# Tile 0 loaded in three batches, tiles 0 and 1 with their layers in pairs, and layer 0 as six products and a rest

## The edit

Layer 0 covers the 39 * 40 / 2 unordered pairs of fields by shifted copies, three shifts to a tile of 117 rows. Before, these were seven products of two copies of 1024 columns. Now they are six such products, with seven more rows each in two of them, and a rest (LEFT): 64 rows, whose two banks of 512 columns lie on the two halves of the partitions, so that one VectorE product is 128x512 and its two matmuls have 64 rows each. Tile 0 is transposed, written and loaded in three batches of fields while the gather goes on, and x(0,1) is loaded into the room of t_tiles half 1 and of s_tiles 3 and 4. Tiles 0 and 1 run layer 0 of both halves, then layer 1 of both halves; x(1,1) and x(2,1) are loaded into the same room. The accumulator of layer 0 is doubled, and the transposes' one has half its size. ScalarE issues the writes of y in the paired part. The rest of the tiles keep the old order.

```diff
-SHIFT_BASE_STEP = [(9, 1), (24, 1), (18, 2), (24, 3), (4, 3)]
+SHIFT_BASE_STEP = [(0, 1), (3, 1), (6, 1), (0, 0), (17, 0)]
-X_ORDER = (0, 2, 1, 3, 4)
+X_ORDER = (3, 0, 1, 2, 4)
+LEFT = (NX, NX)
+LEFT_SHIFTS = (18, 19)
+LEFT_ROWS = 32
+HALF = P // NBANK
+ROWS0 = P0 + SPARE
+SPARE_RIGHT, SPARE_LEFT = 4, 3
+BATCHES = ((0, 2), (2, 4), (4, 5))
-UNITS0 = [[(0, 2)], [(0, 3), (1, 3), (2, 3)], [(0, 4), (1, 4), (2, 4)]]
+UNITS0 = [[LEFT], [(0, 3), (1, 3), (2, 3)], [(0, 4), (1, 4), (2, 4)]]
+PAIRED = 2
...
+        left_tiles = sb("left_tiles", [P, 2, BANK])
+        spare_head, spare_right = t_tiles[:, 1], s_tiles[:, SPARE_RIGHT]
+        spare_lefts = s_tiles[:, SPARE_LEFT, :].rearrange("p (a c) -> p a c", c=BANK)
-        ps_x = ps("ps_x", [P, HALVES * COLS])
-        ps_0 = ps("ps_0", [P, COLS])
+        ps_x = ps("ps_x", [P, COLS])
+        ps_0 = [ps(f"ps_0{h}", [P, COLS]) for h in range(HALVES)]
...
+            def load_first_x(n, h):
+                head, right, lefts = (x_tiles, x_tiles[:, NX - 1, :], left_tiles) if h == 0 else \
+                    (spare_head, spare_right, spare_lefts)
+                sp.wait_ge(first_written[n], 16 * FIRST_WRITES[n])
+                for side in range(2):
+                    for q in range(NBANK):
+                        for run in LEFT_RUNS[side][n]:
...
+                for j in X_ORDER:
+                    tile = right if j == NX - 1 else head[:, j, :]
+                    for run in X_RUNS[j][n]:
+                        sp.dma_start(tile[run[0] * GROUPS:run[1] * GROUPS, :], first_x_view(h, j, run))\
+                            .then_inc(first_x[h][j], 16)
...
+            def load_paired_x(i):
+                sp.wait_ge(units_formed, before(i, L0_PAIRED).units)
+                sp.wait_ge(x_written, (i + 1) * (16 * X_WRITES))
...
+                for j in X_ORDER:
+                    tile = spare_right if j == NX - 1 else spare_head[:, j, :]
+                    sp.dma_start(tile[0:P0, :], x_view(i + 1, 1, j)).then_inc(first_x[1][j], 16)
...
-            write_x(0)
-            load_x(0, 0)
-            load_s(0, 0)
-            load_x(0, 1, C0.units)
-            write_y(0, 0)
-            load_t(0, 0)
-            write_y(0, 1)
-            load_t(0, 1)
+            write_first_x(0)
+            load_first_x(0, 0)
+            load_first_x(0, 1)
+            write_first_x(1)
+            load_first_x(1, 0)
+            write_first_x(2)
+            load_first_x(2, 0)
+            load_first_x(1, 1)
+            load_first_x(2, 1)
+            load_s(0, 0, S_BEGIN, None)
+            def paired_tile(i):
+                spare_free = before(i, L1_EVEN).units
+                load_t(i, 0)
+                load_s(i, 0, S_END, spare_free)
+                load_t(i, 1)
+                load_s(i, 1, S_BEGIN, spare_free + S_BEGIN[1])
+                load_s(i, 1, S_END, spare_free + S_END[1])
+                write_x(i + 1)
+                load_x(i + 1, 0, spare_free)
+                load_s(i + 1, 0, S_BEGIN, before(i, L1_PAIRED).units + S_BEGIN[1])
+                load_paired_x(i)
...
+            def left_part(acc, slot, first):
+                weights = w0_sb[:, PLAIN0.index(LEFT), :]
+                for q in range(NBANK):
+                    rows = slice(q * HALF, (q + 1) * HALF)
+                    mm = nc.tensor.matmul(acc[:, q * BANK:(q + 1) * BANK], weights[rows], unit_ring[rows, slot, 0, :],
+                                          start=first, stop=False)
+                mm.then_inc(plains_used, 1)
...
+            def form_left(slot, lefts):
+                nc.vector.tensor_tensor(unit_ring[:, slot, 0, :], lefts[:, 0, :], lefts[:, 1, :],
+                                        ALU.mult).then_inc(units_formed, 1)
...
             layer0(0, PROLOGUE, 0, 0, previous=())
-            layer0(0, L0_ODD, 0, 1, previous=STEPS0)
-            layer1(0, L1_EVEN, 0, sums_of(None, 0), previous=STEPS0 + STEPS0)
-            layer0(0, L0_EVEN, 1, 0)
-            layer1(0, L1_ODD, 1, joins_of(0))
+            for i in range(PAIRED):
+                layer0(i, L0_ODD, i, 1, previous=STEPS0 if i == 0 else STEPS1 + STEPS0)
+                layer1(i, L1_EVEN, 0, sums_of(i - 1 if i > 0 else None, i), previous=STEPS0 + STEPS0)
+                layer1(i, L1_PAIRED, 1, joins_of(i), previous=STEPS1)
+                layer0(i, L0_PAIRED, i + 1, 0)
```

More of the change, by code:

```diff
@@ L64, with batch_of, runs_by_batch, count_runs @@
 X_WRITES = 3
+BATCHES = ((0, 2), (2, 4), (4, 5))
+PER_PIECE = P // D
+BATCH_FIELDS = [(lo * PER_PIECE, min(hi * PER_PIECE, F)) for lo, hi in BATCHES]
+FIRST_WRITES = [1 + (lo < AGAIN) for lo, _ in BATCHES]
+def batch_of(row):
+    return next(n for n, (lo, hi) in enumerate(BATCH_FIELDS) if lo <= row % F < hi)
+def runs_by_batch(needed):
+    latest = [max(batch_of(row) for row in rows) for rows in needed]
+    runs = [[] for _ in BATCHES]
+    begin = 0
+    for r in range(1, len(latest) + 1):
+        if r == len(latest) or latest[r] != latest[begin]:
+            runs[latest[begin]].append((begin, r))
+            begin = r
+    return runs
+X_RUNS = [runs_by_batch([[r + base + step * g for g in range(GROUPS)] for r in range(F)])
+          for base, step in SHIFT_BASE_STEP]
+SPARE_RUNS = {j: runs_by_batch([[f + r] for r in range(SPARE)]) for j, f in SPARE_FROM.items()}
+LEFT_RUNS = [runs_by_batch([[r + shift for shift in shifts] for r in range(LEFT_ROWS)])
+             for shifts in ((0,), LEFT_SHIFTS)]
+def count_runs(runs):
+    return sum(len(run) for run in runs)
+FIRST_LANDED = [16 * (count_runs(X_RUNS[j]) + (count_runs(SPARE_RUNS[j]) if j in SPARE_FROM else 0))
+                for j in range(NX)]
+FIRST_LEFT_LANDED = 16 * NBANK * sum(count_runs(runs) for runs in LEFT_RUNS)
 RY, RX, UY, VX = 4, 5, 16, 8
-UNITS0 = [[(0, 2)], [(0, 3), (1, 3), (2, 3)], [(0, 4), (1, 4), (2, 4)]]
+UNITS0 = [[LEFT], [(0, 3), (1, 3), (2, 3)], [(0, 4), (1, 4), (2, 4)]]
 UNITS1 = [[(0, j), (1, j), (2, j)] for j in range(RY)] + [[(3, j), (4, j)] for j in range(RY)]
@@ L75 @@
 S_FREE = ((1, 0, 2), NBANK * 4), ((4, 3), NBANK * 8)
+S_BEGIN, S_END = S_FREE
 def steps_of(units, split_at):
@@ L151 @@
 PER_TILE = plus(C0, C0, C1, C1)
+L1_PAIRED = plus(C0, C0, C1)
+L0_PAIRED = plus(C0, C0, C1, C1)
+PAIRED = 2
 assert PER_TILE.units % NUNIT == 0 and C0.splits == 0 and C1.splits == len(SPLIT_AT)
@@ L255, in interaction_kernel @@
         gathered = [sem(f"gathered{n}") for n in range(EMBS)]
+        first_gathered = [sem(f"first_gathered{n}") for n in range(len(BATCHES))]
+        first_transposed = sem("first_transposed")
+        first_staged = sem("first_staged")
+        first_written = [sem(f"first_written{n}") for n in range(len(BATCHES))]
+        first_x = [[sem(f"first_x{h}_{j}") for j in range(NX)] for h in range(HALVES)]
+        first_left = [sem(f"first_left{h}") for h in range(HALVES)]
         gather_begun = sem("gather_begun")
@@ L311, in x_view, with spare_view, left_view, first_x_view @@
                            [[D * P, F], [step * D * P, GROUPS], [1, COLS]])
+        def spare_view(i, h, j):
+            rows = x_dram[i]
+            return bass.AP(rows.tensor, rows.offset + SPARE_FROM[j] * (D * P) + h * COLS,
+                           [[D * P, SPARE], [1, COLS]])
+        def left_view(i, h, side, q):
+            rows = x_dram[i]
+            shift, apart = ((0, 0), (LEFT_SHIFTS[0], LEFT_SHIFTS[1] - LEFT_SHIFTS[0]))[side]
+            return bass.AP(rows.tensor, rows.offset + shift * (D * P) + h * COLS + q * BANK,
+                           [[D * P, LEFT_ROWS], [apart * D * P, len(LEFT_SHIFTS)], [1, BANK]])
+        def first_x_view(h, j, run):
+            base, step = SHIFT_BASE_STEP[j]
+            rows = x_dram[0]
+            return bass.AP(rows.tensor, rows.offset + (base + run[0]) * (D * P) + h * COLS,
+                           [[D * P, run[1] - run[0]], [step * D * P, GROUPS], [1, COLS]])
+        def first_spare_view(h, j, run):
+            rows = x_dram[0]
+            return bass.AP(rows.tensor, rows.offset + (SPARE_FROM[j] + run[0]) * (D * P) + h * COLS,
+                           [[D * P, run[1] - run[0]], [1, COLS]])
+        def first_left_view(h, side, q, run):
+            rows = x_dram[0]
+            shift, apart = ((0, 0), (LEFT_SHIFTS[0], LEFT_SHIFTS[1] - LEFT_SHIFTS[0]))[side]
+            return bass.AP(rows.tensor, rows.offset + (shift + run[0]) * (D * P) + h * COLS + q * BANK,
+                           [[D * P, run[1] - run[0]], [apart * D * P, len(LEFT_SHIFTS)], [1, BANK]])
         def s_view(i, h, k):
@@ L328, in _, with write_first_x, to @@
                 sp.dma_start(dst[:], src).then_inc(consts_in, 16)
-            sp.wait_ge(feat_zeroed, 1)
+            sp.wait_ge(feat_zeroed, 3)
             sp.dma_start(feat_b[0:D, :], dense_t).then_inc(dense_in, 16)
+            def write_first_x(n):
+                lo, hi = BATCHES[n]
+                lines = LAST_PIECE if hi == PIECES else P
+                def to(line, count):
```

(199 more changed lines are left out.)

95 lines of the change are left out of this document (69 added, 26 removed).

## The computation

```python
e = jnp.stack([tbl_0[ids[:, 0]], ..., tbl_38[ids[:, 38]]], axis=1)      # x: 2048 x 39 x 16
def _cin_layer(h, h0, W, b):
    z = jnp.einsum('bhd,bmd->bhmd', h, h0)
    z = z.reshape(z.shape[0], -1, z.shape[-1])
    y = jnp.einsum('oc,bcd->bod', W, z) + b[None, :, None]
    return jax.nn.relu(y)
y0 = _cin_layer(x, x, W0, b0)                          # 39 * 39 pairs to 128
next_hidden, direct0 = (y0[:, :64, :], y0[:, 64:, :])
direct1 = _cin_layer(next_hidden, x, W1, b1)           # 64 * 39 pairs to 128
z = jnp.sum(jnp.concatenate([direct0, direct1], axis=1), axis=-1)
h = jnp.concatenate([z, dense_ctx], axis=1)
h = jnp.maximum(h @ W_top1 + b_top1, 0.0)
h = jnp.maximum(h @ W_top2 + b_top2, 0.0)
y = h @ W_top3
```

## The kernel as it stood

| | before |
|---|---|
| median of three runs | 1536.02 us |
| the profiled execution's own time | 1536.87 us |
| its span in the trace | 1534.9 us |
| TensorE (PE) busy | 1445.9 us, 94% |
| VectorE (DVE) busy | 1409.7 us, 92% |
| GpSimd (POOL) busy | 1035.8 us, 67% |
| ScalarE (ACT) busy | 546.1 us, 36% |
| moved by DMA | 254.53 MB, mean 166 GB/s |
| granted TensorE clock, mean | 0.997 |

### Its profile

How to read it: one execution, slowest core, us unless ns; L and a number is a source line. 1 busy time by engine, 2 the same in 40 slices (tenths; PEclk the granted TensorE clock), 3 DMA queues, 4 the chain that set the end, 5 groups by cost and what they waited for, 6 DMA issues and landing times.

```text
span 1534.9 us, 14836 instructions
## 1 busy us (share of the span) xinstructions
PE 1445.9 (94%) x4384; PEld 818.7 (53%) x4384; DVE 1409.7 (92%) x1006; ACT 546.1 (36%) x452; POOL 1035.8 (67%) x643
## 2 busy tenths in 40 slices
PE   0189999999999999999999999999999999999999
PEld 0035555555555555555555555555555555555557
DVE  1068999999999999999999999999999999999972
ACT  0022434334333343334233343333233333343346
POOL 7788888888888886798888888885988860000000
PEclk9989999999999999999999999999999999999999
DMA  2478877777777877667768877676667776564500
GB/s 68 107 182 208 196 184 183 184 176 181 184 169 185 195 184 180 176 172 178 183 171 193 191 185 185 157 185 189 173 171 197 183 182 187 161 178 117 151 0 1
DMA packets 105999, 254.53 MB, mean 166 GB/s; under 512 B 19169, under 2 KB 47697, under 8 KB 105962
## 3 DMA queue, kind: packets, MB, share of 16 engines
q1 hardware_dynamic: 85530, 248.83, 62.6%
q0 software_dynamic: 20448, 5.45, 4.5%
HBM read 236.50 MB, written 17.70 MB: 166 GB/s over the span
## 4 chain that ended last, share of the span: by engine, by line
DVE 44%; PE 26%; issue 20%; DMA 5%; POOL 2%; DVEq 1%; SPq 1%; ACT 0%; POOLq 0%; ACTq 0%
DVE unit_ring L778 31%; PE ps L449 16%; DVE low_ring L817 11%; PE ps L459 7%; DMA s_tiles<-x_rows 3%; POOL emb L418 2%; DVE feat_a L862 2%; DMA x_tiles<-x_rows 2%; DVE direct_sums L855 1%; DMA y_rows<-hidden 1%; PE ps L557 0%; PE ps L559 0%; PE ps L558 0%; DVEq L796 0%; PE ps_x L559 0%
## 5 line engine op out<-in xcount | busy, mean ns | idle before, releaser
L418 POOL DMA_INDIRECT emb<-in_tbl,ids_ring x624 | 1026.6, 1645 | 190.1 <-issue 190.1
L449 PE MATMUL ps<-unit_ring,w_sb 128*128 128x512 f32 (+1 forms) x2176 | 986.4, 597 | 27.4 <-DVE unit_ring L778 25.2
L778 DVE TENSOR_TENSOR unit_ring<-s_tiles,t_tiles 128x1024 f32<-128x1024 f32 (+1 forms) x512 | 740.2, 1489 | 0.9 <-DMA s_tiles<-x_rows 0.2
L449 PEld LDWEIGHTS ps<-unit_ring,w_sb 128*128 128x128 f32 (+1 forms) x2176 | 411.7, 191 | 457.6 <-issue 413.2
L637 ACT ACTIVATE high_ring<-unit_ring 128x1536 fp32r<-128x1536 f32 (+1 forms) x256 | 323.8, 1271 | 554.0 <-DVE unit_ring L778 549.3
L817 DVE TENSOR_TENSOR low_ring<-unit_ring,high_ring 128x1536 fp32r<-128x1536 f32 (+1 forms) x256 | 381.4, 1490 | 6.3 <-ACT high_ring L637 6.3
L459 PE MATMUL ps<-high_ring,w_high 128*128 128x512 f32 x640 | 353.7, 553 | 3.6 <-DVE low_ring L817 3.6
L778 DVE TENSOR_TENSOR unit_ring<-x_tiles 117x1536 f32<-117x1536 f32 (+1 forms) x160 | 253.0, 1650 | 70.3 <-DMA x_tiles<-x_rows 70.3
L459 PE MATMUL ps<-low_ring,w_high 128*128 128x512 f32 x640 | 251.9, 394 | 0.0
L459 PE MATMUL ps<-high_ring,w_low 128*128 128x512 f32 x640 | 249.2, 389 | 0.0
L459 PEld LDWEIGHTS ps<-high_ring,w_high 128*128 128x128 f32 x640 | 120.6, 188 | 82.1 <-issue 57.2
(11 more groups left out here) (39 smaller groups left out, 196.8 us busy)
## 6 DMA issues: line engine op xcount, KB each, us to landing
s_tiles<-x_rows SPq DMA_DIRECT2D x160, 512.0 KB, 9.8
x_tiles<-x_rows SPq DMA_DIRECT2D x160, 468.0 KB
t_tiles<-y_rows SPq DMA_DIRECT2D x128, 512.0 KB, 8.1
emb<-in_tbl,ids_ring POOLq DMA_INDIRECT x624
x_rows<-x_stage SPq DMA_DIRECT2D x32, 256.0 KB, 2.4
y_rows<-hidden SPq DMA_DIRECT2D x32, 256.0 KB, 6.7
x_tiles<-in_wt SPq DMA_DIRECT2D x2, 512.0 KB, 7.5
x_rows<-x_stage SPq DMA_DIRECT2D x16, 56.0 KB, 2.0
```

What stands on the lines that cost most here:

```text
L418: nc.gpsimd.indirect_dma_start(out=emb[i % EMBS][:, f * D:(f + 1) * D], out_offset=None, in_=tables[f], in_offset=bass.IndirectOffsetOnAxi ...
L449: mm = nc.tensor.matmul(acc[:, q * BANK:(q + 1) * BANK], weights[:, order.index(pair), :], unit_ring[0:rows, slot, n * len(banks) + at, :] ...
L778: nc.vector.tensor_tensor(out[:, 0:len(unit) * len(banks), :], operand(left, [a for a, _ in unit]), operand(right, [b for _, b in unit]), ...
```

## A guess before measuring

VectorE was taken to bound the kernel from about 103 us, TensorE nearly as full. Product 9, start 13, pairs minus 10 and gap 5 gave 17 us gained, so 1519 us, range 1502 to 1533.

## On the chip

Slower: a run takes 1.7% more time than it did.

The changed kernel takes 1562.84 us (median of four runs, 1560.16 to 1566.87) against 1535.76 us; the ratio is 1.0171, with a 95% interval of 1.0156 to 1.0186. The profiled execution took 1560.16 us, its span is 1558.4 us, 23.5 us longer than before.

What follows compares the result with a forecast made beforehand.

Steps and rivals of the forecast that it cites:

- The narrower product: Layer 0 of each tile: half-wide product, two 64-row matmuls on separate array halves; 9 us gained over 15 tiles.
- two cases: Narrow matmuls side by side: period falls 0.9 us, 13 us gained; one after the other: about 0.2, 3 us.
- The start: Rows written and loaded during the gather: layer 0 at 63 to 66 us, layer 1 at 90, 13 us gained.
- The pairs: Loads of x(1,1) and x(2,1) take about 12 us, 7 covered: VectorE idles 5 us twice, minus 10.
- The gap near 120 us: VectorE's wait of 4.8 us near 120 us goes: 5 us gained.
- a way to end slower: Matmuls in sequence 3, start 8, gap 5, paired loads minus 30: 1550 us; chance of slower 0.10.

## Afterwards

### Why the prediction of a faster kernel was wrong

The main cause of the measured outcome is the pairing of tiles 0 and 1: with the pairs alone taken out of the changed kernel it took 1520.59 us, 15 us less than before the change, and with them 1562.84 us. The pairs cost 42 us, and the rest of the change gains 15.

- **The narrower product, counted as 9 us.** The mechanism was right, the size too small: the repeated tile went from 86.67 to 85.69 us, 15 us over the kernel. The 9 lay between two cases, 13 if the narrow matmuls run side by side and 3 if one after the other. The four records of a half's two narrow matmuls take 1.06 us, where four wide ones take 1.72, and that was enough for TensorE to keep the pace of VectorE. The forecast had counted only two records a half for the wide ones, 0.86 us. The Trainium skill (TensorE: Matmul & The Clock Gate, "Part 3: Packing small matmuls — row/col tiling") says that matmuls placed on different row tiles of the array run concurrently; the trace agrees in part, with 1.6 times the speed of wide ones, not twice.

- **The start, counted as 13 us.** It gave 4.8: layer 1 began at 98.6 us, where the forecast had 90 and the kernel before 103.4. Layer 0 did begin at 65.7, within the forecast 63 to 66, but its wide products began at 70.6, only 4.4 us earlier than before, and were all formed at 77.4. The step that failed is the way from there to layer 1. It goes through TensorE, the write of y (the hidden half) and the load of t(0,0), and takes 21 us here as before (81.8 to 103.4). The write alone takes 7.3 us until SyncE can issue the load (7.2 before):

```profile
86.72 0.57 ACTq L876 DMA_DIRECT2D y_rows<-hidden  x1
...
94.06 2.46 SPq L543 DMA_DIRECT2D t_tiles<-y_rows  x4
```

The forecast put layer 1 just 3 us behind the last products of both halves, at 87; these were formed at 92, and VectorE then waited 6.6 us for t(0,0). Loading x(0,0) and x(0,1) whole after the gather instead of in batches, with no pairs, moved the begin of layer 1 by just 3.7 us.

- **The pairs, counted as 5 us of waiting each.** This is the step that turned the sign. VectorE waited 10.9 and 13.8 us for x(1,1) and x(2,1), which can be loaded only when layer 1 has left their room, with 7 us of work to cover the load. The forecast took 12 us for the load, from x(0,0), which had no other load ahead of it. That was one of its transfers, followed from 62.63 us to its landing; from its first issue to its first wide product x(0,0) took 15.1 us in the kernel before:

```profile
59.88 4.95 SPq L352 DMA_DIRECT2D x_tiles<-x_rows  x5
...
75.00 6.76 DVE L778 TENSOR_TENSOR unit_ring<-x_tiles 117x1536 f32<-117x1536 f32 x4 [5.19 <-DMA x_tiles<-x_rows]
```

Counted the same way, the paired loads took 20 and 23 us, with x(i+1,0) and s(i+1,0) ahead of them in the queues. With x(i+1,0) loaded earlier they took 15 and 18, and the kernel 1555.6 us. So the load was taken 3 us too short by the way of counting, and 5 more were the queue ahead of it; why x(2,1) takes 3 us more than x(1,1) stays open.

- **What the forecast did not name: the wait on s behind the pairs.** In the first tile of the old order, tile 2, VectorE waited 10.9 us for s(2,1), where the kernel before waited 0.2 at the same place of its first tile. SyncE issues its loads in one fixed order:

```profile
332.32 0.59 SPq L537 DMA_DIRECT2D y_rows<-hidden  x1
...
341.46 2.52 SPq L543 DMA_DIRECT2D t_tiles<-y_rows  x4
344.02 3.17 SPq L532 DMA_DIRECT2D s_tiles<-x_rows  x5
```

There s(2,1) stands behind x(3,0) and t(2,1), whose y was still being written, and is issued at 344.0 us, 6 us before VectorE needs it. The wait was 8.5 us, one tile earlier, with tile 0 alone paired, and 3.1 with no pair. The order as its cause is read from the trace and was not tested alone.

- **High parts inside the pairs, not named either.** Four waits took 6.6 us. Two (2.0 and 1.5) stand behind ScalarE's evacuation of layer 1 of half 0, which in the pairs comes right ahead of the first high part of half 1; this is read from the trace. The other two (1.6 and 1.5) stand behind the staging of the next tile: with the staging moved to layer 1 of half 0 they were gone, and waits of 5.0 and 4.3 us came there.

- **The gap near 120 us, counted as 5 us gained.** It moved and did not go. It is the wait for the third high part in the first tile of the old order, where ScalarE first stages the next tile: 4.83 us in tile 0 before, 4.70 in tile 2 of the changed kernel, 4.30 in tile 0 with no pair.

The sum had 17 us of gain. With the measured terms (the narrower product, the start, the gap, the late loads, the wait on s, the high parts in the pairs) it is 15 + 4.8 + 0.1 - 24.7 - 10.7 - 6.6 = -22 us, against a span that grew by 23.5. The prediction also named a way to end slower, at 1550 us: narrow matmuls in sequence, 15 us of waiting for each paired load and 8 us gained at the start. The paired loads came near it and the start gained even less, but the matmuls kept the pace, and that way, too, left out the 17 us of the wait on s and the high parts.

### What to carry to other kernels

A buffer that borrows the room of another is loaded at the moment that room falls free, and only the work between that moment and its first use covers the load; here 7 us of work stood against a load of 15 to 23. A load's time is counted from its first issue to its first use, with the queue that will stand ahead of it; the time of one of its transfers was 3 us too short here, and the queue added 5. An order that is changed for some tiles has to be handed back to the old one, and the passage needs its own line in the sum: the wait that the old order begins with moved there unchanged (4.7 us), and a wait on s grew from 0.2 to 10.9.

### What the runs showed of the hardware that was not expected

The issues themselves take time on SyncE: twelve for one x of 2.9 MB took 8.4 us, where the five of x(0,0) before took 5.0, and a load of 28 KB held the queue 0.47 us where one of 468 KB held it 0.87. Yet the load in twelve issues, once x(1,0) was loaded earlier, reached its first wide product 15.2 us after its first issue, and the load in five 15.1 us (it had five loads of s right behind it), so no cost of the cutting shows in the load's own time. And 18.7 MB more of traffic in the whole kernel, at 196 instead of 180 GB/s between 400 and 1400 us, cost nothing there that shows: VectorE was busy 999.3 us of that 1000 in both kernels.
